# Biases as PSUM rows, masks in fp32r, paired value projections and a new step order in an eight-core transformer kernel

**Profile.** One profiled execution on the slowest core, in us unless ns is written; L12 is line 12 of the kernel. 1 busy time (PEld: TensorE's weight loads), 2 busy tenths in 40 slices (PEclk: granted clock), 3 DMA queues, 4 the chain that ended last, 5 costly groups with the idle time before them and its releaser, 6 DMA issues.

```text
span 862.6 us, 13798 instructions; the slowest of 8 cores (841.6 to 862.6 us)
## 1 busy us (share of the span) xinstructions
PE 704.7 (82%) x4753; PEld 612.6 (71%) x4753; DVE 533.8 (62%) x1443; ACT 350.3 (41%) x759; POOL 282.3 (33%) x394
## 2 busy tenths in 40 slices
PE   0977488247869788999999899999989998699758
PEld 0766375226758777788899787898987887568747
DVE  2444854874586585876639867763888644663452
ACT  2123245022344444655335555643546532253221
POOL 6035541221355033736301455451035420341000
PEclk9998688657687897899899898999999999779869
DMA  7200000002041000000013000000400003600004
GB/s 204 77 2 1 0 1 1 0 1 80 1 132 40 2 12 12 18 5 2 25 43 105 22 12 12 1 26 1 147 13 22 11 2 97 221 1 1 2 1 150
DMA packets 13421, 32.44 MB, mean 38 GB/s; under 512 B 2932, under 2 KB 6158, under 8 KB 13224
## 3 DMA queue, kind: packets, MB, share of 16 engines
q1 hardware_dynamic: 13352, 31.54, 12.0%
HBM read 31.47 MB, written 0.07 MB: 37 GB/s over the span
## 4 chain that ended last, share of the span: by engine, by line
PE 57%; DVE 21%; issue 10%; POOL 7%; ACT 4%; DMA 1%; POOLq 0%; DVEq 0%; ACTq 0%
PE psum L1349 10%; PE psum L1296 4%; PE psum L1025 4%; PE psum L1407 3%; PE psum L1320 3%; PE psum L1027 3%; PE psum L1026 3%; PE psum L1327 3%; PE psum L1367 3%; DVE negmax L2149 2%; DVE q_parts L2137 2%; PE psum L1357 2%; POOL rot_cos L976 2%; PE psum L1433 1%; POOL rot_sin L975 1%
## 5 line engine op out<-in xcount | busy, mean ns | idle before, releaser
L1349 PEld LDWEIGHTS psum<-v_ones,probs_block 128*128 128x128 f32 x1088 | 153.7, 206 | 11.4 <-issue 0.5
L1349 PE MATMUL psum<-v_ones,probs_block 128*128 128x65 f32 x1088 | 146.8, 282 | 0.0
L1662 ACT ACTIVATE probs_block<-psum 128x512 f32<-128x512 f32 x136 | 81.1, 598 | 105.1 <-PE psum L1327 104.3
L2149 DVE TENSOR_REDUCE negmax<-psum 128x2 f32<-128x1024 f32 (+3 forms) x104 | 88.2, 850 | 45.2 <-PE psum L1301 30.8
L988 POOL TENSOR_TENSOR q_shift<-ident,negmax 64x256 fp32r<-64x256 f32 x104 | 67.0, 645 | 133.7 <-issue 77.1
L975 POOL TENSOR_TENSOR rot_sin<-rot_sin,rope 128x256 f32<-128x256 f32 x80 | 61.6, 771 | 95.4 <-DVE rot_sin L2122 93.9
L1296 PE MATMUL psum<-k_high,q_parts 128*128 128x512 f32 (+3 forms) x208 | 76.3, 428 | 10.3 <-DVE negmax L2149 5.8
L1327 PE MATMUL psum<-q_shift,k_low 128*128 128x512 f32 x136 | 71.4, 525 | 6.1 <-POOL q_shift L988 6.1
L1320 PE MATMUL psum<-q_parts,k_high 128*128 128x512 f32 x136 | 69.2, 509 | 0.0
L976 POOL TENSOR_TENSOR rot_cos<-rot_cos,rot_sin 128x256 f32<-128x256 f32 (+1 forms) x88 | 64.5, 733 | 6.9
L2137 DVE TENSOR_TENSOR q_parts<-rot_cos,q_parts 64x256 fp32r<-64x256 f32 (+1 forms) x112 | 59.3, 530 | 9.8 <-ACT q_parts L1654 7.5
(11 more groups left out here) (356 smaller groups left out, 1664.1 us busy)
## 6 DMA issues: line engine op xcount, KB each, us to landing
stream<-in_expert_w SPq DMA_DIRECT2D x32, 384.0 KB, 3.3
stream<-in_expert_w SPq DMA_DIRECT2D x8, 768.0 KB, 6.5
aw<-in_attn_w SPq DMA_DIRECT2D x16, 224.0 KB, 2.6
wo_sb<-in_wo SPq DMA_DIRECT2D x4, 512.0 KB, 3.6
rope<-in_rope SPq DMA_DIRECT2D x1, 1024.0 KB, 6.4
nv_space<-in_nvw SPq DMA_DIRECT2D x1, 768.0 KB, 10.1
work<-in_l1wq SPq DMA_DIRECT2D x1, 512.0 KB
work<-in_l1wk SPq DMA_DIRECT2D x1, 512.0 KB
```

What stands on the lines that cost most here:

```text
L1349: mm = pe.matmul(bank[5 + i % 2][:, h * VC:(h + 1) * VC], probs_block[:, b % PBUFS, tok(h)], v_ones[:, g, kb, :], start=first and h == 0, ...
L1662: nc.scalar.activation(probs_block[:, b % PBUFS, :], bank[2 + b % SBUFS], ACT.Exp).then_inc(block_exp, 1)
L2149: nc.vector.tensor_reduce(negmax[:, i % 3, 2 * pair:2 * pair + 2], scores, AX.X, ALU.max, negate=True).then_inc(max_done, 1)
```

**Timings so far.**

- median of 3 executions: 861.47 us (857.99 to 865.19)
- span of the profiled execution (core 1, the slowest): 862.6 us; its core spans run from 841.6 us
- busy: PE / PEld / DVE: 704.7 / 612.6 / 533.8 us
- busy: ACT / POOL: 350.3 / 282.3 us
- mean granted TensorE clock, core 1: 0.873 of full speed

**Task.**

```python
# layer 0: x += attention(x, ctx) @ fc_w.T + fc_b ;  x += relu-like ffn with ternary weights + b2
# layer 1: x += attention(x, ctx) @ Wo + bo       ;  x += nvfp4 feed-forward:
def fake_quant_nvfp4(x, global_scale):     # per block of 16
    ...
s_w = FP8_MAX * FP4_MAX / jnp.max(jnp.abs(w))     # one maximum for each of three weight matrices
# layer 2: x += attention(x, ctx) @ Wp + bp       ;  x += four times:
q = rope(x @ wq); k = rope(x @ wk); v = x @ wv    # 16, 4, 4 heads of 64
scores = q k^T / 8 + causal_bias
out = softmax(scores) @ v @ wo
out = out + moe(...)                              # 8 experts, top 2
# layer 3: x += attention(x, ctx) ; x += moe(...)
```

**Modification.** The biases of four stage outputs were added to x by GpSimd into a tile of their own (`xb`), which VectorE then added to the PSUM result. Now a matmul of a row of ones with the bias row starts the PSUM group, and VectorE adds the result to x itself. The maxima of the three nvfp4 weight matrices over the partitions were taken by `partition_all_reduce` on GpSimd; now TensorE transposes them, VectorE reduces and spreads them, and TensorE transposes back. The causal masks and their identity turn from bf16 to fp32r, and where two heads' row scores share a bank, one matmul masks both. The value projection of two groups is one matmul of 128 columns instead of two of 64, with one eviction; it reads the loaded weights directly and no longer waits for the split of the others. The biases' load shrinks from 128 copies to one row. And the slots of many steps are changed, so the order of every engine's queue differs.

```diff
-            sp.dma_start(fcw[:, :], a["fcw"]).then_inc(ld_0, 16)
-            sp.dma_start(bias_row[:, :, :], a["bias_row"].partition_broadcast(P)).then_inc(ld_0, 16)
+            sp.dma_start(fcw[:, :], a["fcw"]).then_inc(ld_b, 16)
+            sp.dma_start(bias_row[:, :, :], a["bias_row"].unsqueeze(0)).then_inc(ld_b, 16)
...
-            def add_bias(s, h):
...
-                pool.tensor_tensor(half(xb, h), half(x, h),
-                                   bias_row[:, BIAS_ROW[s], :].unsqueeze(1).broadcast_to([P, TPH, P]),
-                                   ALU.add).then_inc(biased, 1)
...
-                    pool.partition_all_reduce(gmax[:, :], wmax[:, :], P, bass.bass_isa.ReduceOp.max).then_inc(gmax_ready, 1)
...
             def stage_out(s, h):
...
+                if s in BIAS_ROW:
+                    pe.wait_ge(ld_b, 32)
+                    for t in range(TPH):
+                        pe.matmul(to[:, tok(t)], one_row[:, :], bias_row[:, BIAS_ROW[s], :], start=t == 0, stop=False)
...
             def project(l, g, h, j):
...
-                pe.wait_ge(awl_ready, number("aw_low", l, g))
                 if j == VALUES:
+                    for group in (g, g + 1):
+                        pe.wait_ge(ld_aw[group], 16 * (l + 1))
                     for i, t in enumerate(tiles):
-                        mm = pe.matmul(to[:, i * HD:(i + 1) * HD], xnT[:, tok(t)], aw[:, g, AW_V:AW_V + HD],
-                                       start=True, stop=True)
+                        mm = pe.matmul(to[:, tok(i)], xnT[:, tok(t)], aw[:, g:g + 2, AW_V:AW_V + HD], start=True, stop=True)
                 else:
+                    pe.wait_ge(awl_ready, number("aw_low", l, g))
...
             def rows(i, pair):
...
-                        mm = pe.matmul(to[:, n - P:n], ident_bf[:, :], causal_rows[:, :], start=False,
-                                       stop=e == 1 or not pair_in_bank(i))
+                if pair_in_bank(i):
+                    both = bank[pair][:, 0:2 * n].rearrange("p (e n) -> p e n", e=2)[:, :, n - P:n]
+                    mm = pe.matmul(both, ident_r[:, :], causal_rows[:, :, :].broadcast_to([P, 2, P]), start=False, stop=True)
+                else:
...
+                            mm = pe.matmul(bank[e][:, n - P:n], ident_r[:, :], causal_rows[:, 0, :], start=False, stop=True)
...
-                    pe.matmul(to, ident_bf[:, :], causal_block[:, :, :], start=False, stop=False)
+                    pe.matmul(to, ident_r[:, :], causal_block[:, :, :].broadcast_to([P, HPG, P]), start=False, stop=False)
...
+                elif part == "turn_max3":
+                    to = take_spare("turn_max3", (), P)
+                    pe.wait_ge(weights_dve, number("absolute_max3"))
+                    pe.transpose(to[0:3, :], wmax[:, :], ident[:, :]).then_inc(max3_full, 1)
+                elif part == "spread_max3":
+                    to = take_spare("spread_max3", (), 3)
+                    pe.wait_ge(weights_dve, number("matrix_max3"))
+                    pe.transpose(to, gmax_rows[:, :], ident[0:3, 0:3]).then_inc(max3_full, 1)
...
             def values_out(l, g, h):
...
-                    act.wait_ge(block_used, FIRST_BLOCK[SWEEPS.index((l - 1, g, TPH)) + 1])
+                    act.wait_ge(block_used, FIRST_BLOCK[SWEEPS.index((l - 1, g + 1, TPH)) + 1])
...
+            def matrix_max3():
+                dve.wait_ge(max3_full, 1)
+                link(nc.vector.tensor_reduce(gmax[:, :], bank[spare_bank("turn_max3")][0:3, 0:P], AX.X, ALU.max))
+                nc.vector.tensor_copy(gmax_rows[:, :], gmax[:, :].broadcast_to([3, P])).then_inc(weights_dve, 1)
...
-                    dve.wait_ge(biased, number("bias", s, h))
-                    ins = nc.vector.tensor_tensor(to, bank[b][:, 0:HS], half(xb, h).rearrange("p t d -> p (t d)"), ALU.add)
+                    ins = nc.vector.tensor_tensor(to, bank[b][:, 0:HS], to, ALU.add)
```

Some of the changed slots, of about 80 (in the first block of lines units are us, in the second slots of 2.3 us):

```diff
-STAGE_AT = ((2, 9.62), (23.62, 33.4), (34.32, 50.7), (73.1, 92.8), (101.77, 119.97), (123.37, 141.57))
+STAGE_AT = ((2, 9.62), (23.62, 32.15), (34.19, 50.7), (73.1, 92.8), (101.77, 119.97), (123.19, 141.72))
...
-        us(t + 0, "context_low", s)
-        us(t + 0, "keys_high", s)
-        us(t + 0.5, "keys_low", s)
+        us(t + 3.08, "context_low", s)
+        us(t + 1.8, "keys_high", s)
+        us(t + (0.5 if s else 5.5), "keys_low", s)
...
-        normed_features(t if s else 1.86 + 4.5 * h, s, h)
+        normed_features(t if s else 1.46 + 2.6 * h, s, h)
...
-                at(start + b - base - LEAD + 0.33, "probs", b)
+                at(start + b - base - LEAD + 0.13, "probs", b)
...
-            at(slot + e + 0.55, "silu", l, h, e)
-            at(slot + e + 0.84, "gate", l, h, e)
+            at(slot + e + 0.33, "silu", l, h, e)
+            at(slot + e + 1.08, "gate", l, h, e)
...
-        after = (-7.5, -2.92, 1.16, 8.83) if l > 0 else (-8, -2.1, 5.24, 8.86)
+        after = (-7.57, -2.69, 1.16, 8.83) if l > 0 else (-8, -4.85, 5.21, 8.85)
```

More of the change, by code:

```diff
@@ L99, in query_cols_in_half, with first_of_pair, values_at @@
     return query_cols(l, qt % TPH)
+def first_of_pair(g):
+    return g - g % 2
+def values_at(l, g, h):
+    return first_of_pair(g) + (1 if l > 0 and h == 0 else 0)
 def projections(l, h):
@@ L128, in project @@
     def project(slot, l, g, h, j):
-        at(slot, "project", l, g, h, j)
[L130 to L136, removed]
+        if j == VALUES:
+            if g == values_at(l, g, h):
+                at(slot, "project", l, first_of_pair(g), h, j)
+                at(slot + 0.32, "values_out", l, first_of_pair(g), h)
+            return
+        at(slot, "project", l, g, h, j)
+        at(slot + 0.37, "rotate", l, g, h, j)
+        at(slot + 0.55, "rope", l, g, h, j)
+        at(slot + 1.22, "high", l, g, h, j)
+        at(slot + 1.89, "low", l, g, h, j)
     def project_group(slot, step, l, g, h):
@@ L153, in attend @@
             at(slot + 0.54, "shift", i)
-            at(last + 0.86, "normalise", i)
+            at(last + 0.88, "normalise", i)
             at(last + 1.21, "turn", i)
@@ L201, in normed_features @@
         layer_norm(t, s, h)
-        us(t + 2.3, "ln_features", s, h)
+        us(t + 2.09, "ln_features", s, h)
         us(t + 1.9, "x_high", s, h)
         us(t + 2.7, "x_low", s, h)
-        us(t + 0, "bias", s, h)
     def stage_out(t, s, h):
@@ L286, in nvfp4_ffn @@
         stage_out(t + 25.5, 3, h)
-    context_keys(0.7, 0)
-    us(0.3, "masks", 0)
+    context_keys(1.57, 0)
+    us((-0.86), "masks", 0)
     context_values(6, 0)
-    us(16.7, "absolute_sums")
-    us(17, "mean")
-    us(17.3, "mean_scale")
+    us(10.91, "absolute_sums")
+    us(17.2, "mean")
+    us(17.65, "mean_scale")
     for m in range(2):
-        us(22.2 + 5 * m, "ternary", m)
-    us(19.1, "query_weights_high")
-    us(30.1, "query_weights_low")
+        us(22.67 + 2.07 * m, "ternary", m)
@@ L299, in transformer_steps @@
+    us(19.69, "query_weights_high")
+    us(29.35, "query_weights_low")
     for n in range(2):
@@ L302, in transformer_steps @@
         us(21.08 + n, "values_of2", n)
[L303 to L306, removed]
+        us(23.93 + n, "values_of2_out", n)
+    us(19.96, "absolute_max3")
+    us(24.2, "turn_max3")
+    us(25.3, "matrix_max3")
+    us(25.37, "spread_max3")
+    us(26.5, "scales3")
     for m in range(3):
         us(43.47 + 0.27 * m, "scale_weights3", m)
-        us(44.97 + 4.1 * m, "binades3", m)
-        us(45.8 + 7.8 * m, "round_weights3", m)
+        us(45.41 + 5.35 * m, "binades3", m)
+        us(47.28 + 7.06 * m, "round_weights3", m)
         us(64 + m, "weights3", m)
         us(65.7 + m, "weights3_out", m)
-    us(5.24, "constants")
+    us(5.31, "constants")
     us(30.15, "weights4_high")
-    us(28.55, "weights4_low")
+    us(28.31, "weights4_low")
     us(35.22, "masks", 4)
@@ L336, in transformer_steps @@
     for g in range(NG):
[L337 to L343, removed]
+        split_projections(start - 17.25 + g, 0, g)
+    normed(start - 8.82, 0, 0, 0)
+    ready = [project_group(start - 7.19 + 1.58 * g, 0.5, 0, g, 0) for g in range(2)]
+    normed(start + 3.51, 0, 0, 1)
+    ready += [project_group(start - 2.8 + 3 * (g - 2), (-0.11), 0, g, 0) for g in range(2, NG)]
     per_group = sum(half_tiles(1)) + TPH
@@ L362, in transformer_steps @@
         normed(middle - 0.51, l + 1, 0, 0)
-        after = (-7.5, -2.92, 1.16, 8.83) if l > 0 else (-8, -2.1, 5.24, 8.86)
-        ready = [project_group(middle + after[g], 0.69, l, g, 1) for g in range(NG)]
-        ready[0] = max(ready[0], second + NE - 0.65)
+        after = (-7.57, -2.69, 1.16, 8.83) if l > 0 else (-8, -4.85, 5.21, 8.85)
+        ready = [project_group(middle + after[g], 0.7, l, g, 1) for g in range(NG)]
+        ready[0] = max(ready[0], second + NE - 0.61)
         start = attend(middle, sweeps[NG * TPH:], ready)
         for g in range(NG):
[L370 to L373, removed]
+            split_projections(middle + 4.37 + per_group * g, l + 1, g)
```

(53 more changed lines are left out.)

124 lines of the change are left out of this document (61 added, 63 removed).

**Effect.** New time over old: 0.9694, so faster.

| | before | after |
|---|---|---|
| median | 861.47 us | 834.71 us |
| ratio of the two | | 0.9694, interval 0.9654 to 0.9733 |
| span of the profiled execution, slowest core | 862.6 us | 832.4 us |
| spans of the eight cores in it | 841.6 to 862.6 us | 824.5 to 832.4 us |
| busy PE / DVE / POOL | 704.7 / 533.8 / 282.3 us | 687.4 / 526.4 / 273.3 us |

The change makes the kernel 26.8 us faster. Three stretches, cut at the first and the last matmul of row scores and averaged over the eight cores of the profiled executions, say where: the stages before the sweeps went from 237.3 to 225.7 us, the sweeps and experts from 537.4 to 526.0 us, the rest from 75.9 to 76.8 us.

What follows compares the result with a forecast made beforehand. From about 200 to 700 us TensorE's queue was taken as the bound, before that chains through all engines. Terms summed to about minus 18 us, two thirds to all arriving: likeliest 847 us, range 833 to 861 us.

Steps and rivals of the forecast that it cites:

- The order: Changed slots in every engine's queue: held as likely to cost as to give, so no term of its own in the sum.
- The reordering at the start: Kernel start: GpSimd's 3.39 us placement of low keys comes behind the first norm instead of ahead, about minus 2 us.
- The value projections: Two groups per projection: 128 matmul records become 64 of double width at about the same cost each, some 9 us less.
- a page full of nines: Profile from about 200 to 700 us: TensorE busy eight to ten tenths, so a matmul taken off should mostly show.
- The masks: Causal masks in fp32r: row masks 45.7 to about 37.2 us, block masks plus 4 us, net about minus 4 us.
- The all-reduce: Maximum over partitions: VectorE's 5.08 us wait replaced by small transposes and one reduction of about 1.5 us, about minus 3 us.
- The biases as TensorE work: Bias matmuls add some 4 us where TensorE idles; GpSimd's bias additions were mostly off the chain: zero.
- The strongest way to the slower side: New order and paired value eviction put some 0.5 us of wait into each of 52 sweeps, 26 us, about 870 us.

**Why the prediction was right in its time and wrong in its cause.**

The prediction said 847 us, 833 to 861 us; measured were 834.7 us, near its lower end. That the time fell inside is in part luck, since the sum credited the operations and gave nothing to the order. The main cause of the outcome is the new order of the steps in each engine's queue. With all new operations and the old order the kernel took 863.5 us, as long as before (861.2 us beside it). With the old operations and the new order it took 835.5, 840.5 and 848.4 us. With the old order put back only ahead of the inner transformer the kernel took 851.0 us, 16.3 us more than the change: about half of the gain lies there and half in the sweeps, the attention steps and experts of the inner transformer.

- **The order.** This is the step that failed: the prediction held that "the new order is as likely to cost as to give", and counted 2 us for one reordering at the start. With the new operations the order was worth 28.8 us. Ahead of the inner transformer it is the whole gain: its first row scores came at 237.3 us before, at 239.5 us with the new operations in the old order, at 225.1 us with the old operations in the new order, and at 225.7 us in the change. One of the waits that went there: VectorE's sums of the ternary weights stood behind its last maxima of the half, with a matmul of TensorE behind them. In the sweeps the profiled executions show order and operations needing each other. In the change TensorE idles 56.5 us there, has half clock for 70.4 us and is at work for 469.5 us, 15.7 us less than before, and the sweeps took 526.0 us against 537.4 us before. With the same operations in the old order it idled 61.9 us, had half clock for 90.0 us and was at work for 479.5 us: the sweeps took 541.4 us. The new order with the old operations left them at 535.5 us in its profiled execution, which was the longest of the three; how far the sweeps' part is the order's alone stays open. It also stays open why the operations cost 1.5 to 5.6 us each by the mean of the cores when put back one by one, while with all of them put back two of three executions were as short as the change by that mean.
- **The reordering at the start** (2 us) was undersized. With GpSimd's 3.39 us placement of keys put ahead of the first norm again, and VectorE's split and placement of keys with it, the first row scores came 3.1 us later, and the kernel took 843.1 us, 8.3 us more by the slowest core and 4.2 us by the mean.
- **The value projections**, the largest term (9 us). Their matmuls did halve, 20.6 to 10.5 us busy. But with four of 64 columns again in place of two of 128 the kernel took 834.9 us, the same as the change: TensorE's 6 us more in the sweeps were met by 4.4 us less idle time. What failed is the reading that a page full of nines means that each matmul taken off the queue shows in the time. TensorE idled 50 us or so in the sweeps all the same, and it is in these gaps that the saving went.
- **The masks** (4 us). The sign was right and the size too small: with bf16 masks and unmerged row masks the kernel took 848.2 us, ratio to before 0.9878 where the change has 0.9694. The mean of the cores rose by 5.6 us, the median of the slowest by 13.8 us (832.7 to 846.5 us). The masks' own records fell by 14.2 us busy (row masks 45.7 to 32.2 us, block masks 20.3 to 19.6 us, where 4 us more were forecast for the latter), but such records overlap. The prediction missed that the fp32r matmul behind a bf16 mask also takes longer (0.58 us against 0.40 us), and that the metric is the slowest core, whose time in the sweeps went with its microseconds at half clock (44 to 82 us over the cores, against 65 to 75 us in the change). The Trainium skill (TensorE: Matmul & The Clock Gate, Weight-path perf modes) says that weights which are not fp32 load faster. The trace agrees (103 ns for a row mask's bf16 load before, 203 ns for its fp32r load after), and still fp32r masks were the better choice here.
- **The all-reduce** (3 us). It went, and with it the step of 5.08 us on the chain. The prediction read this as VectorE's wait; VectorE waited for 4.2 us of it. It was not put back alone. The kernel with old operations and new slots still had it, and reached the first row scores at 225.1 us, the change at 225.7 us, so whatever it cost was made up before the sweeps. The Trainium skill (GPSIMD Engine Reference, Instruction dispatch) gives some 6 us for the first call of a freshly loaded library function; the trace agrees with 5.7 us of idle GpSimd ahead of a 0.38 us operation.
- **The biases as TensorE work** (zero in the sum) were not put back either.
- **The bias load** was not in the sum. With 128 copies of the biases loaded again, and the first masks waiting for them, the kernel took 837.3 us, VectorE began 1.3 us later, and the first row scores came 3.1 us later; the intervals of the two ratios overlap.
- **The strongest way to the slower side**, an unmet wait in each sweep from the order and the paired eviction, giving some 870 us, didn't come: the change took 834.7 us. The order was the large term, with the other sign.

**What to carry to other kernels.**

In a program of fixed queues, where a change alters operations and order together, the order deserves a term of its own, of either sign: run the new operations in the old order, and the old operations in the new, before crediting any operation. Slots that suit one set of operations can spoil another: here the new operations in the old slots made the sweeps 4.0 us longer. A busy share of 90% is not a bound; a step is worth what its removal leaves after the gaps beside it have taken their part. Where the metric is the slowest of several cores, compare the spread and the half-clock time of the cores too, not only one core's sum.

**What the runs showed of the hardware that was not expected.**

- Eight cores with the same program can differ by 2% in one execution: with bf16 masks the cores of one execution took 823.1 to 839.4 us at clocks of 0.900 to 0.879, with fp32r masks 824.5 to 832.4 us at 0.890 to 0.881. The same shows in the other kernels: from its fastest to its slowest core an execution differed by 14.6 us (the kernel before), 17.6 us (old operations in the new order) and 19.3 us (the bf16 masks put back), medians of the executions, and by 5.9 to 13.8 us in the six kernels with fp32r masks. Why was not tried.
- A 512-column bf16 matmul between two fp32r ones saves nothing: 0.78 us for the three, against 0.71 us with all in fp32r, at full clock. From start to start, for pairs of 256-column scores with two bf16 masks or one fp32r mask of both it was 0.217 us of TensorE's time for each score and 0.053 us for each mask before, 0.144 us and 0.154 us for a pair's mask after: 0.54 and 0.44 us a pair.
- A record of the fp32 value projections lasts 289 ns at 64 columns and at 128. From start to start it is 0.121 and 0.126 us: twice the columns cost hardly more.
